# A fused attention and feed-forward layer on 8 cores: reordered start, attention step and output loads

**Profiler page.** How to read it: one execution, slowest core, us unless ns; L and a number is a source line. 1 busy time by engine, 2 the same in 40 slices (tenths; PEclk the granted TensorE clock), 3 DMA queues, 4 the chain that set the end, 5 groups by cost and what they waited for, 6 DMA issues and landing times.

```text
span 1958.9 us, 28949 instructions; the slowest of 8 cores (1954.1 to 1958.9 us)
## 1 busy us (share of the span) xinstructions
PE 1901.0 (97%) x10768; PEld 984.8 (50%) x10768; DVE 510.5 (26%) x1528; ACT 388.2 (20%) x999; POOL 144.0 (7%) x265
## 2 busy tenths in 40 slices
PE   3999999999999999999999999999999999999999
PEld 3645556656565656544444444444444444444444
DVE  4445455545455454401010101000000010000101
ACT  2313343434334344510000000000000000000000
POOL 2000000000000000000000000000000000000000
PEclk9999999999999999999999999999999999999999
DMA  7763536463554646354444444444665555555551
GB/s 204 162 116 62 103 64 118 75 120 62 103 96 69 108 71 112 70 103 76 76 76 76 77 78 78 78 79 76 131 127 119 97 109 107 94 121 98 120 100 38
DMA packets 101943, 188.24 MB, mean 96 GB/s; under 512 B 44576, under 2 KB 54176, under 8 KB 100656
## 3 DMA queue, kind: packets, MB, share of 16 engines
q0 software_dynamic: 37184, 134.40, 42.0%
q1 hardware_dynamic: 62320, 47.81, 8.7%
q10 hardware_dynamic: 2304, 4.20, 0.6%
HBM read 294.53 MB, written 12.65 MB: 157 GB/s over the span
## 4 chain that ended last, share of the span: by engine, by line
PE 89%; DVE 4%; DMA 3%; DVEq 2%; issue 2%; ACT 0%; POOL 0%; ACTq 0%; SPq 0%; POOLq 0%
PE bank L468 54%; PE bank L568 21%; PE bank L578 6%; PE bank L461 5%; DMA o_sb<-o_scr 2%; PE ps_t L497 1%; DVEq L640 1%; DVE x1s L637 1%; DVE tA L636 1%; DMA u_tok<-u_ext 1%; DVE stats L593 1%; DVEq L685 1%; DVE xr L642 1%; DMA early<-w_slots 1%; DVE sm L678 0%
## 5 line engine op out<-in xcount | busy, mean ns | idle before, releaser
L468 PE MATMUL bank<-xn,w 128*128 128x512 bf16 (+1 forms) x5376 | 1136.9, 371 | 0.0
L468 PEld LDWEIGHTS bank<-xn,w 128*128 128x128 bf16 x5376 | 521.4, 98 | 570.7
L568 PE MATMUL bank<-h_hi,w 128*128 128x512 bf16 x1312 | 288.4, 379 | 0.0
L433 POOL DMA_DIRECT2D w<-w_slots x252 | 133.1, 530 | 1769.0 <-PE bank L468 1111.1
L568 PEld LDWEIGHTS bank<-h_hi,w 128*128 128x128 bf16 x1312 | 128.4, 98 | 154.8
L662 DVE TENSOR_TENSOR h_hi<-tg,bank 128x512 bf16<-128x512 f32 x82 | 56.4, 688 | 511.5 <-PE bank L468 511.5
L568 PE MATMUL bank<-h_lo,w 128*128 128x512 bf16 x736 | 164.1, 379 | 1.3 <-DVE h_hi L662 1.3
L726 DVE SCALAR_TENSOR_TENSOR ob<-bank,bo_sb,tg 128x512 f32<-128x512 f32 x32 | 24.0, 751 | 507.5 <-PE bank L578 507.5
L772 ACT ACTIVATE tg<-bank 128x512 f32<-128x512 f32 x82 | 49.0, 597 | 506.4 <-PE bank L468 506.3
L782 ACT ACTIVATE p<-sm,n 128x208 bf16<-128x208 f32 x256 | 116.9, 459 | 67.4 <-DVE n L678 61.6
L846 ACT ACTIVATE tg<-bank 128x512 f32<-128x512 f32 x32 | 19.1, 597 | 536.6 <-PE bank L568 536.6
(11 more groups left out here) (63 smaller groups left out, 974.1 us busy)
## 6 DMA issues: line engine op xcount, KB each, us to landing
w<-w_slots POOLq DMA_DIRECT2D x254, 512.0 KB, 6.2
u_tok<-u_ext SPq DMA_DIRECT2D x9, 1024.0 KB, 10.0
ut<-u_t SPq DMA_DIRECT2D x32, 256.0 KB, 6.1
out_t<-ob SPq DMA_DIRECT2D x32, 256.0 KB, 3.0
k_c<-xr SPq DMA_DIRECT2D x192, 24.0 KB, 2.3
q_pad<-xr SPq DMA_DIRECT2D x128, 32.0 KB, 3.3
o_scr<-o_buf ACTq DMA_DIRECT2D x16, 256.0 KB, 5.8
o_sb<-o_scr SPq DMA_DIRECT2D x1, 4096.0 KB, 30.2
```

The source lines that it names most:

```text
L433: g.dma_start(out=buffers[b][:], in_=d_w[i]).then_inc(s_w[b], 16)
L468: ins = t.matmul(p[:, 0:ln], w[:, kc * 128:(kc + 1) * 128], xn[:, kc, lo:lo + ln], start=(kc == 0), stop=(kc == 15))
L568: ins = t.matmul(pg[hf][:], w[:, ic * 128:(ic + 1) * 128], hid(s * 16 + ic)[:, hf * 512:(hf + 1) * 512], start=(s == 0 and ic == 0), stop= ...
```

**Old kernel.**

| | before |
|---|---|
| median of 3 runs | 1959.32 us |
| the profiled execution | 1960.43 us |
| its span, slowest core (2) | 1958.9 us |
| spans of the eight cores | 1954.1 to 1958.9 us |
| granted TensorE clock, all cores | 1.000 |
| TensorE busy | 1901.0 us (97%) |
| VectorE busy | 510.5 us (26%) |
| ScalarE busy | 388.2 us (20%) |

**Reference program.**

```python
xn = layernorm(x)                        # x: 2 x 4096 x 2048, f32
q, k, v = split(xn @ Wqkv.T + bqkv)      # 32 heads of 64
q, k = rope(q), rope(k)
# each block of 64 queries sees its own block and both neighbours,
# masked to |distance| <= 64, and 16 sinks per head
p = softmax(concat([q @ sinks.T, mask(q @ kband.T)]) / sqrt(64))
O = p[..., :16] @ sinks + p[..., 16:] @ vband
s = O @ Wo.T + bo
gate, up = split(xn @ w_gate_up.T)       # 8192 each
g = silu((silu(gate) * up) @ w_down.T)
x = x + s * g
```

**Patch.** Two token tiles are requested before any weight has landed (the third waits for the first weight slot); the two memsets of `q_pad` move from GpSimd to VectorE. The preparation of a token tile is split into units of its own in stage 0, `s` (statistics), `n` (normalise) and `t` (transpose), with transposes between the two value groups; both halves of the first gate and up units come after the values. VectorE runs its part of an attention step ahead of the unit's eviction and no longer behind it. Transposes come four steps after the scores (before: three), the weighted sums five (before: four), with a fourth buffer for the probabilities and their sums. The load of the attention's outputs is split into four transfers, each waited for where it is read, and the wait for the last hidden chunk moves to its matmul.

```diff
-LAG = 4
+LAG = 5
@@ stage_units, st == 0
-        for tt in range(NT):
-            out.append(("t", 0, tt))
-            if tt >= NT - 2:
-                out.append((("g", "u")[tt - NT + 2], 0, 0))
-            out.extend([("v", 0, tt), ("v", 1, tt)])
-        out.extend([("g", 0, 1), ("u", 0, 1)])
+        out.extend([("s", 0, 0), ("n", 0, 0), ("s", 0, 1), ("t", 0, 0), ("n", 0, 1), ("v", 0, 0),
+                    ("t", 0, 1), ("v", 0, 1), ("s", 0, 2), ("n", 0, 2), ("v", 1, 0), ("v", 1, 1),
+                    ("t", 0, 2), ("s", 0, 3), ("n", 0, 3), ("s", 0, 4), ("v", 0, 2), ("v", 1, 2),
+                    ("t", 0, 3), ("n", 0, 4), ("s", 0, 5)])
+        for tt in range(3, NT):
+            out.append(("v", 0, tt))
+            out.extend([(k, 0, tt + d) for k, d in (("t", 1), ("n", 2), ("s", 3)) if tt + d < NT])
+            out.append(("v", 1, tt))
+        out.extend([("g", 0, 0), ("g", 0, 1), ("u", 0, 0), ("u", 0, 1)])
@@ buffers
-    rs = [sb(f"rs{i}", [128, 2], F32) for i in range(3)]
+    rs = [sb(f"rs{i}", [128, 2], F32) for i in range(4)]
-    p_bf = [sb(f"p{i}", [128, 2 * SW], BF16, at) for i in range(3)]
+    p_bf = [sb(f"p{i}", [128, 2 * SW], BF16, at) for i in range(4)]
@@ sync
-                if 1 <= tt <= 4:
-                    s.wait_ge(s_w[tt - 1], 16)
+                if 2 <= tt <= 5:
+                    s.wait_ge(s_w[tt - 2], 16)
...
-            s.dma_start(out=o_sb[:], in_=d_o.rearrange("a p t -> p a t")).then_inc(s_ol, 16)
+            for i in range(4):
+                s.dma_start(out=o_sb[:, 4 * i:4 * i + 4, :],
+                            in_=d_o[4 * i:4 * i + 4].rearrange("a p t -> p a t")).then_inc(s_ol[i], 16)
@@ gpsimd
-            g.memset(q_pad[0][:], 0.0).then_inc(s_z, 1)
-            g.memset(q_pad[1][:], 0.0).then_inc(s_z, 1)
@@ tensor
-                wa, wb = (weights if tt == 0 else held)("v", x, 0), (weights if tt == 0 else held)("v", x, 1)
...
-                    if x == 0 and kc % 8 == 0:
-                        t.wait_ge(s_x1 if kc else s_x0, tt + 1)
-                    w = wa if kc < 8 else wb
+                    if kc % 8 == 0:
+                        w = (weights if tt == 0 else held)("v", x, kc // 8)
+                        if x == 0:
+                            t.wait_ge(s_x1 if kc else s_x0, tt + 1)
...
-                        if 3 <= j < NPT + 3:
-                            transposes(j - 3)
                         if 4 <= j < NPT + 4:
-                            weighted(j - 4)
-            for i in range(2):
-                n = UNIT[("u", NCH - 1, i)]
-                t.wait_ge(s_free[n % 4], n // 4 + 1)
+                            transposes(j - 4)
+                        if 5 <= j < NPT + 5:
+                            weighted(j - 5)
...
+                            if oc == 0 and s * 16 + ic == NCH - 1:
+                                n = UNIT[("u", NCH - 1, hf)]
+                                t.wait_ge(s_free[n % 4], n // 4 + 1)
...
-                if oc == 0:
-                    t.wait_ge(s_ol, 16)
...
+                        if oc == 0 and hf == 0 and kc % 4 == 0:
+                            t.wait_ge(s_ol[kc // 4], 16)
@@ vector
+            v.memset(q_pad[0][:], 0.0)
+            v.memset(q_pad[1][:], 0.0).then_inc(s_z, 1)
...
+                    for j in steps_after(st, k):
+                        if j < NPT:
+                            maxima(j)
+                        if 2 <= j < NPT + 2:
+                            normalise(j - 2)
+                    if kind == "s":
+                        statistics(i)
+                        reciprocal_deviation(i)
+                    elif kind == "t":
                         first_half(i)
-                        if i + 2 < NT:
-                            statistics(i + 2)
-                            reciprocal_deviation(i + 2)
...
-                    for j in steps_after(st, k):
-                        if j < NPT:
-                            maxima(j)
-                        if 2 <= j < NPT + 2:
-                            normalise(j - 2)
@@ scalar
-                if j >= 3:
-                    sc.wait_ge(s_tp, j - 2)
+                if j >= 4:
+                    sc.wait_ge(s_tp, j - 3)
...
+                    if kind == "s":
+                        deviation(i)
+                    elif kind == "n":
+                        normal(i)
+                    elif kind == "t":
                         second_half(i)
-                        if i + 1 < NT:
-                            normal(i + 1)
-                        if i + 2 < NT:
-                            deviation(i + 2)
...
-                        if 3 <= j < NPT + 3:
-                            evict_transposes(j - 3)
-                        if 4 <= j < NPT + 4 and j % 2 == 1:
-                            evict_weighted(j - 4)
+                        if 4 <= j < NPT + 4:
+                            evict_transposes(j - 4)
+                        if 5 <= j < NPT + 5 and j % 2 == 0:
+                            evict_weighted(j - 5)
```

More of the change, by code:

```diff
@@ L76, in stage_units @@
     return out
-WEIGHT = {"t": 0, "q": 8, "k": 6, "v": 4, "g": 8, "u": 8}
+WEIGHT = {"s": 0, "n": 0, "t": 0, "q": 8, "k": 6, "v": 4, "g": 8, "u": 8}
 NST = len(CHUNKS)
@@ L103, in unit_table @@
         for u in stage_units(st):
-            if u[0] != "t":
+            if u[0] not in "snt":
                 idx[u] = len(idx)
@@ L118, in slot_list @@
         for kind, x, i in stage_units(st):
-            if kind == "t":
+            if kind in "snt":
                 continue
@@ L317, in build_program @@
         s_os = [sem(f"s_os{i}") for i in range(2)]
-        s_ol = sem("s_ol")
+        s_ol = [sem(f"s_ol{i}") for i in range(4)]
         s_ut = [sem(f"s_ut{i}") for i in range(4)]
@@ L366, in _ @@
             value_halves(1)
-            s.wait_ge(s_z, 2)
+            s.wait_ge(s_z, 1)
             for g in range(NG):
@@ L493, in transposes @@
                     t.wait_ge(s_pt, j)
-                p = p_bf[j % 3]
+                p = p_bf[j % 4]
                 for n, col in enumerate((0, 128, 208, 288)):
@@ L519, in _ @@
                 for k, (kind, x, i) in enumerate(stage_units(st)):
+                    if kind in "sn":
+                        continue
                     if kind == "t":
@@ L548, in _ @@
                             t.wait_ge(s_snk, 32)
-                            t.wait_ge(s_z, 2)
+                            t.wait_ge(s_z, 1)
                         if j < NPT:
                             scores(j)
-                        if 3 <= j < NPT + 3:
-                            transposes(j - 3)
                         if 4 <= j < NPT + 4:
-                            weighted(j - 4)
-            for i in range(2):
-                n = UNIT[("u", NCH - 1, i)]
-                t.wait_ge(s_free[n % 4], n // 4 + 1)
+                            transposes(j - 4)
+                        if 5 <= j < NPT + 5:
+                            weighted(j - 5)
             for oc in range(16):
@@ L572, in _ @@
                 w = weights("o", oc, 0)
-                if oc == 0:
-                    t.wait_ge(s_ol, 16)
                 for hf in range(2):
-                    p = bank_of(n + 2 + hf)
+                    p = bank_of(NU + 4 * oc + 2 + hf)
                     for kc in range(16):
+                        if oc == 0 and hf == 0 and kc % 4 == 0:
+                            t.wait_ge(s_ol[kc // 4], 16)
                         ins = t.matmul(p[:], w[:, kc * 128:(kc + 1) * 128],
@@ L683, in normalise @@
                 v.wait_ge(s_ex, j + 1)
-                v.reciprocal(rc[j % 2][:], rs[j % 3][:])
+                v.reciprocal(rc[j % 2][:], rs[j % 4][:])
                 v.drain()
-                p = p_bf[j % 3]
+                p = p_bf[j % 4]
                 v.tensor_scalar_mul(p[:, 0:SW], p[:, 0:SW], rc[j % 2][:, 0:1])
                 v.tensor_scalar_mul(p[:, SW:2 * SW], p[:, SW:2 * SW], rc[j % 2][:, 1:2]).then_inc(s_nm, 1)
[L690 to L693, removed]
             tables = False
@@ L777, in exponentials @@
                 sc.wait_ge(s_mx, j + 1)
-                if j >= 3:
-                    sc.wait_ge(s_tp, j - 2)
+                if j >= 4:
+                    sc.wait_ge(s_tp, j - 3)
                 for hh in range(2):
                     cols = slice(hh * SW, (hh + 1) * SW)
-                    ins = sc.activation(p_bf[j % 3][:, cols], sm[j % 2][:, cols], AF.Exp,
+                    ins = sc.activation(p_bf[j % 4][:, cols], sm[j % 2][:, cols], AF.Exp,
                                         bias=n2[j % 2][:, hh:hh + 1], scale=-1.0,
-                                        accum_out=rs[j % 3][:, hh:hh + 1])
+                                        accum_out=rs[j % 4][:, hh:hh + 1])
                 ins.then_inc(s_ex, 1)
@@ L810, in _ @@
             sc.activation(rt[:], one[:], AF.Sqrt)
-            deviation(0)
-            normal(0)
-            deviation(1)
             tables = False
```

**Forecast.** TensorE was taken as the bound, busy 1901.0 of 1958.9 us; attention 16.4, start 8 and outputs 2.5 sum to 26.9 us, so 1959.3 - 26.9 = 1932.4 us. Predicted 1932 us, 1925 to 1943 us 8 times in 10.

**After the run.** Change in run time: -1.1%.

The changed kernel takes 1943.28 us, the median of six runs (1940.05 to 1943.85), against 1959.4 us for the kernel before in the same rounds: 16.1 us less, or 0.9918 of it. It is faster by about 0.8%. The ratio over the rounds is 0.9894 (95% interval 0.9848 to 0.994). Runs in which a die ran at a lowered clock are left out of the ratios of the experiments, but this one takes in a run of the kernel before at 1983.49 us (the other five took 1958.57 to 1960.04 us, and with those alone no round could give less than 1940.05 / 1960.04 = 0.9898), so the medians are the better figure here. The forecast of 1932 us was 11 us too low, and the time stands just above the upper end of the range.

A forecast was written before the change was run, and what follows sets the result against it.

The forecast's parts named there:

- The attention term: Attention stages: lag 5 and VectorE's step first remove nearly all of TensorE's 18.4 us wait for probabilities, 2 us kept; 16.4 us gained.
- Evictions that come later keep no bank from TensorE: Attention steps: evictions come later by one step's work, but four banks stand between an eviction and its reuse.
- the strongest way to a slower kernel: Attention steps: a bank kept from TensorE exposes a 368 ns masked reduction at 128 steps, 47.1 us, 1979.5 us; slower: 0.04.
- The start's term: Start: the second token tile loaded at once and shorter waits gain 8 us, 7.5 us plus half a microsecond.
- the 15.2 us wait: Before the value matmuls: first transposes copied out only behind token tile 1's statistics; loading it at once gains 7.5 us.
- the short ones: Start: the six short waits of TensorE, from which half a microsecond is gained.
- nothing else on TensorE's stream changes: TensorE's whole stream: apart from the three places the change acts on, nothing changes in work.
- Memsets on VectorE "while it waits for the first tile": Start: the memsets moved to VectorE run while it waits for the first token tile; no size given.
- The outputs' 2.5 us: Output blocks: four load parts and waits placed at their use remove 1.5 + 1.3 us, say 2.5.

**Why the forecast had the direction and missed the size.**

The main cause of the outcome is the attention part. Before, TensorE waited 27 times, at most 1.5 us and 18.4 us in all, for probabilities that VectorE had only just normalised; with one more step of lag, or with VectorE's step ahead of the unit's eviction, they are ready in time. With this part alone the kernel took 1942.4 us against 1961.99 us beside it, ratio 0.9899 (0.9883 to 0.9915), and the whole change took 1943.28 us against 1959.4 us, 0.9918 by the medians. Lag alone gave 0.9898, the order on VectorE alone 0.9892. Below, "first scores" is the first matmul group of the attention steps; the start ends there.

- **The attention term, 16.4 us: right in mechanism, too small.** It was taken from TensorE's wait of 18.4 us with 2 us kept back. Measured were 1961.99 - 1942.4 = 19.6 us, and 20.2 us on core 0 from the first scores to the down projection. The better row was that of the weight loads ahead of the same transposes, 22.1 us before and 2.1 us after on core 0: the load for the transposes waits too, and TensorE starts again only behind it. The forecast gave both halves of the change, one more step of lag and VectorE's step first, as the reason together; either is enough.
- **Evictions that come later keep no bank from TensorE: right.** No wait for a free bank appeared, and the strongest way to a slower kernel, 47.1 us from one masked reduction at each of 128 steps, did not happen. VectorE's idle time ahead of that reduction grew from 28.0 to 224.3 us: it waits for scores, and has time for both jobs.
- **The start's term, 7.5 us of the 15.2 us wait and half a microsecond from the short ones: wrong, this is the step that failed.** With the new start alone the kernel took 1963.15 us, ratio 1.0009 (0.9999 to 1.0019). The forecast did say that the DMA engines are full (0.89 to 1.02 of the time from 7 to 26 us) and that an early tile displaces weights, and then priced the displacement at half of the wait with no row for it. The run with the early tile requested, on top of the attention part, shows the price: on its slowest core the wait of 15 us turned into 7.7 and 8.1 us for weights, and the first scores came at a mean of 146.0 us against 145.7 without it. There the early request moved the wait and did not shorten it. The Trainium skill has the mechanism in "DMA: Bandwidth & Descriptors", section "Queues, rings and completion order": a DMA engine takes packets in turn from all queues that have work. The trace agrees in its outcome: the third tile's request, which waits for the first weight slot, went out at 18.62 us on core 1 of the changed kernel, and the second tile's, which waited for the same slot before the change, at 13.13 us. In the whole change TensorE's waits up to the first scores fell by 3.3 us on the mean of the cores (31.4 to 28.1), and its matmuls took 4.6 us longer (114.5 to 119.1).
- **What the new list of stage 0 made of it.** It gets the first values started at 20 us, 10 us earlier than before, and loses the lead to weights (4.0 us on core 1, up to 4.8 us on others), to token tile 3, whose statistics stand behind the copy of tile 2 on VectorE (2.5 us), and to copies that stand behind statistics (7.5 us in six waits on core 1, where the six short waits before made 3.1 us). The first halves of the first gate and up units, 7.2 us of work that stood between the last tiles before, now come after them. The first scores come at 144.1 to 152.1 us (before 144.1 to 147.1).
- **The clock, which the forecast left out.** It held that nothing else on TensorE's stream changes; the matmuls stayed the same, but not their pace. Behind a wait for weights of 4.0 us the granted clock of core 1 is 0.69 over 30 to 35 us, behind one for token tile 3 of 2.5 us it is 0.56 over 45 to 50 us, so TensorE spent part of each at the lower of its two levels (1.2 and 2.4 GHz); 16 value matmuls took 3.57 us there and 1.91 us elsewhere. The Trainium skill's page "TensorE: Matmul & The Clock Gate", section "HAM oscillation — how this bites in real kernels", describes this, work that runs slowly because a wait for a transfer came before it; the trace agrees with the rows just given. The slower matmuls account for the lost lead in the sum (4.6 us more against 3.3 us less waiting), but not all of it would come back with a higher clock: with spare matmuls in two of the gaps the transposes of tile 3 took 1.05 us on the slowest core, not 1.86, and the values behind them started at 48.77 us in both kernels, held by VectorE's copy. Over the start the kernel's own matmuls then took 3.5 us less and the first scores came 1.7 us earlier, at 145.6 us, level with the kernel before. That kernel took 1940.0 us against 1961.62 us, ratio 0.9896; whether it beats the changed kernel stays open.
- **Memsets on VectorE "while it waits for the first tile": not quite.** Each took 3.47 us, the second from 6.29 us on, and the first statistics began behind it at 9.68 us, where they began at 7.34 us before. It cost nothing that counts, because the first copy waits for the second tile's statistics, which began at 15.68 us.
- **The outputs' 2.5 us: in the traces 1.3 us on core 2 and 1.5 us on core 0 for the last hidden chunk, and more where the load of the outputs was late.** The load's own wait was 1.5 us on the slowest core before, absent on core 0, and up to 2.6 us in the runs that left the load whole; after the change none is left on the slowest core. This part was not run by itself, and in the time of the whole kernel it does not stand out.

Put together: forecast 16.4 + 8 + 2.5 = 26.9 us; found about 20 us from attention, nothing from the start, some 1.5 us from the outputs in the traces. That the attention part gave 3 us more than forecast hid some of the start's miss. The medians of the whole change lie only 1959.4 - 1943.28 = 16.1 us apart, so the start seems to have cost the whole kernel some 19.6 + 1.5 - 16.1 = 5 us, an estimate across batches, as the first scores of its slowest core say too (152.1 against 147.1 us); run alone the start cost 1963.15 - 1961.99 = 1.2 us, so the size stays open. What was lost seems to lie in the slowest core: over all six runs of the changed kernel the spans of the cores average 1935.7 us and the slowest 1941.0 us, over the four with the attention part alone 1937.4 and 1940.5 us.

**What to carry to other kernels.**

Where the busiest engine waits often and briefly for another engine's step, look for slack of one step anywhere in the loop, in the lag or in the other engine's order, and try each alone, since here either was enough; price it by the idle time of the weight loads as well as of the matmuls. Where the DMA engines are as full as here (a share near 1.0), asking for one transfer earlier can push back whatever shares them, so ask which transfer the next piece of work needs after that, and price that wait before you count a gain. Before moving a filler behind a stretch that waits for loads, see what will fill the gaps then, and count the pace of the busiest engine behind each gap as well as the gap.

**What the hardware showed that was not expected.**

In these traces the granted clock can read 1.00 early in the kernel even where TensorE is slow: in the kernel before, the first 16 value matmuls after the start's wait took 3.57 us from 30.61 us on in a stretch with a clock of 1.00, and 1.91 us from 38.50 us on. So in the first tens of microseconds the pace is better read from the durations of equal matmuls than from the clock's column.

With the new start the same matmuls up to the first scores took 117.4 to 122.1 us, depending on the core, where they took 113.7 to 115.3 us before, and the first scores spread over 8 us instead of 3. By the clock's column too all eight cores ran lower (0.94 to 0.97 over 15 to 150 us). A start that works in pieces between waits is not only no faster here, it is also less even, and the slowest core gives the time.
